# A constant term folded into a reduction: bond messages of a graph network on one core

## What was changed

The two product buffers get 17 instead of 16 places per sum. ScalarE copies the constant part from PSUM into the seventeenth place, in two activations of 64 elements per group. VectorE's two reductions sum 17 terms and write straight to `y32`; the separate add and the small buffer are gone. The constant's matmul comes first in a group on TensorE instead of last. ScalarE's program is interleaved with the message groups as the others' are: in the first pass each block's `turned_dst` comes after group 1 of the block before, and in the later passes the GRU activations are cut into `turned`, `gates` and `new` between the groups.

```diff
-        msum = work[:, 2 * SB + 1024:2 * SB + 1024 + P]
-        mprod = [alpha[:, 0:1024], work[:, 2 * SB:2 * SB + 1024]]
+        TERMS = BONDF + 1
+        mprod = [x_.rearrange("p (t i k) -> p t i k", t=2, k=TERMS)
+                 for x_ in (alpha[:, 0:64 * TERMS], work[:, 2 * SB:2 * SB + 64 * TERMS])]
...
             lhs = h[:, q * P:(q + 1) * P]
+            if m or b or q:
+                pe.wait_ge(mg_b, PB * EB * m + PB * b + 2 * q)
+            mm(ps[:, 7, 0:P], lhs, vb, start=True, stop=True).then_inc(mg_v, 1)
             for r in range(2):
...
-            pe.wait_ge(mg_y, QB * EB * m + QB * b + q + 1)
-            mm(ps[:, 7, 0:P], lhs, vb, start=True, stop=True).then_inc(mg_v, 1)
+
+        def msg_act_group(act, m, b, q):
+            act.wait_ge(mg_v, QB * EB * m + QB * b + q + 1)
+            for r in range(2):
+                if m or b or q:
+                    act.wait_ge(mg_rd, PB * EB * m + PB * b + 2 * q + r - 1)
+                nc.scalar.activation(mprod[r][:, :, :, BONDF],
+                                     ps[:, 7, 64 * r:64 * r + 64].rearrange("p (t i) -> p t i", t=2),
+                                     ACT.Identity).then_inc(mg_b, 1)
...
             for r in range(2):
                 dve.wait_ge(mg_mm, w + r + 1)
+                if m or b or q:
+                    dve.wait_ge(mg_rd, w + r - 1)
                 v.tensor_tensor(
-                    mprod[r].rearrange("p (t i k) -> p t i k", t=2, k=BONDF),
+                    mprod[r][:, :, :, 0:BONDF],
...
             for r in range(2):
                 dve.wait_ge(mg_pr, w + r + 3)
-                v.tensor_reduce(msum[:, r * 64:(r + 1) * 64],
-                                mprod[r].rearrange("p (u k) -> p u k", k=BONDF), AX.X, ALU.add).then_inc(mg_rd, 1)
-            dve.wait_ge(mg_v, u + 1)
-            dve.wait_ge(mg_rd, w + 2)
-            v.tensor_tensor(y32[:, :, bass.ds(b * BT + 4 * q, 4)].rearrange("p f t -> p t f"),
-                            msum.rearrange("p (t f) -> p t f", f=XF),
-                            ps[:, 7, 0:P].rearrange("p (t f) -> p t f", f=XF), ALU.add).then_inc(mg_y, 1)
-            dve.wait_ge(mg_y, u + 2)
+                dve.wait_ge(mg_b, w + r + 1)
+                v.tensor_reduce(y32[:, :, bass.ds(b * BT + 4 * q + 2 * r, 2)].rearrange("p f t -> p t f"),
+                                mprod[r], AX.X, ALU.add).then_inc(mg_rd, 1)
...
+            turned_dst(0)
+            for b in range(EB):
+                for q in range(QB):
+                    msg_act_group(act, 0, b, q)
+                    if q == 1 and b + 1 < EB:
+                        turned_dst(b + 1)
...
+                return parts(0) + parts(1) + [None]
+
+            dst_msg(act, gru, lambda b, slot, q: msg_act_group(act, m + 1, b, q))
```

More of the change, by code:

```diff
@@ L1744, in build @@
         ld_bond, ld_uw = sem("ld_bond"), sem("ld_uw")
-        mg_mm, mg_v, mg_pr, mg_rd, mg_y = (sem(f"mg_{n}") for n in ("mm", "v", "pr", "rd", "y"))
+        mg_mm, mg_v, mg_pr, mg_rd, mg_b = (sem(f"mg_{n}") for n in ("mm", "v", "pr", "rd", "b"))
         hq = [stage[:, s * SB:(s + 1) * SB] for s in range(2)]
-        msum = work[:, 2 * SB + 1024:2 * SB + 1024 + P]
-        mprod = [alpha[:, 0:1024], work[:, 2 * SB:2 * SB + 1024]]
+        TERMS = BONDF + 1
+        mprod = [x_.rearrange("p (t i k) -> p t i k", t=2, k=TERMS)
+                 for x_ in (alpha[:, 0:64 * TERMS], work[:, 2 * SB:2 * SB + 64 * TERMS])]
         uw4 = uw.rearrange("p (q c) -> p q c", q=4)
@@ L1767, in msg_dve_group @@
             w = PB * EB * m + PB * b + 2 * q
-            u = QB * EB * m + QB * b + q
             for r in range(2):
                 dve.wait_ge(mg_mm, w + r + 1)
+                if m or b or q:
+                    dve.wait_ge(mg_rd, w + r - 1)
                 v.tensor_tensor(
-                    mprod[r].rearrange("p (t i k) -> p t i k", t=2, k=BONDF),
+                    mprod[r][:, :, :, 0:BONDF],
                     ps[:, 3 + 2 * r:5 + 2 * r, :].rearrange("p t (i k) -> p t i k", k=BONDF),
@@ L1827, in start_act, with turned_dst @@
                     a(hs[:, b * SB + c:b * SB + c + n], ps[:, 2 * (b % 4) + p, 0:n], ACT.Identity).then_inc(i_hs, 1)
-            for b in range(EB):
+            def turned_dst(b):
                 for p, (c, n) in enumerate(PARTS):
@@ L1831, in start_act @@
                     a(hd[:, b * SB + c:b * SB + c + n], ps[:, p, 0:n], ACT.Identity).then_inc(i_hd, 1)
+            turned_dst(0)
[4 more added lines that the diff above has]
+                        turned_dst(b + 1)
         def start_dve(dve):
             dve.sem_inc(mg_pr, 2)
-            dve.sem_inc(mg_y, 1)
             dve.wait_ge(ld_bond, 16)
@@ L1840, in start_dve @@
                     msg_dve_group(dve, 0, b, q)
+            dve.wait_ge(mg_rd, PB * EB)
         ering = [stage[:, s * SB:(s + 1) * SB] for s in range(2)]
@@ L2114, in dst_act, with gru, parts, turned @@
             a = nc.scalar.activation
-            def body(b, half, slot):
-                for p, (c, n) in enumerate(PARTS):
+            def gru(b, half, slot):
+                def parts(p):
+                    c, n = PARTS[p]
                     w = 2 * EB * m + 2 * b + p
[L2119 to L2128, removed]
+                    def turned():
+                        act.wait_ge(s["tr"], w + 1)
+                        a(e_at[p], ps[:, 0, 0:n], ACT.Identity).then_inc(s["at"], 1)
+                    def gates():
+                        act.wait_ge(s["mm"], 4 * w + 1)
+                        a(e_r[p], ps[:, 0, 0:n], ACT.Sigmoid, bias=dcol(D_BR)).then_inc(s["rz"], 1)
+                        act.wait_ge(s["mm"], 4 * w + 2)
+                        a(e_z[p], ps[:, 1, 0:n], ACT.Sigmoid, bias=dcol(D_BZ)).then_inc(s["rz"], 1)
+                    def new():
+                        act.wait_ge(s["u"], w + 2)
+                        a(e_n[p], e_u[p], ACT.Tanh, bias=col(C_BIHN)).then_inc(s["n"], 1)
+                    return [turned, gates, new]
+                return parts(0) + parts(1) + [None]
+            dst_msg(act, gru, lambda b, slot, q: msg_act_group(act, m + 1, b, q))
         def dst_dve(dve, m):
@@ L2154, in dst_dve @@
             dst_msg(dve, gru, lambda b, slot, q: msg_dve_group(dve, m + 1, b, q))
+            dve.wait_ge(mg_rd, PB * EB * (m + 2))
         x1s = ag
```

## What the kernel has to compute

```python
edge_mats = (bond_features @ W_bond + b_bond).reshape(-1, d, d)   # d = 32
dst, nbr = pair_indices[:, 0], pair_indices[:, 1]
h = atom_features
for _ in range(4):
    msg = jnp.einsum('eij,ej->ei', edge_mats, h[nbr])
    agg = jax.ops.segment_sum(msg, dst, num_segments=n_atoms)
    h = _gru_cell(agg, h, W_ih, W_hh, b_ih, b_hh)
```

## The kernel as it stood

| what | value |
|---|---|
| time, median of 3 | 5084.49 us (5081.98 to 5084.51) |
| the profiled execution: its own time | 5081.7 us |
| the profiled execution: its span | 5079.6 us |
| VectorE (DVE) busy | 3565.5 us, 70% |
| TensorE (PE) busy | 3739.8 us, 74% |
| ScalarE (ACT) busy | 1623.2 us, 32% |
| GpSimd (POOL) busy | 3138.4 us, 62% |

### Profiler output for the unedited kernel

One profiled execution on the slowest core, in us unless ns is written; L12 is line 12 of the kernel. 1 busy time (PEld: TensorE's weight loads), 2 busy tenths in 40 slices (PEclk: granted clock), 3 DMA queues, 4 the chain that ended last, 5 costly groups with the idle time before them and its releaser, 6 DMA issues.

```text
span 5079.6 us, 40473 instructions
## 1 busy us (share of the span) xinstructions
PE 3739.8 (74%) x11390; PEld 1899.4 (37%) x11390; DVE 3565.5 (70%) x4357; ACT 1623.2 (32%) x2298; POOL 3138.4 (62%) x3159
## 2 busy tenths in 40 slices
PE   2699999747578872675788887787887888788650
PEld 2344444424243362442334333333333433333330
DVE  6666666159977713997577777798789689789840
ACT  0366666210066620003566665102111210311130
POOL 0477777774067777722777777763772775477176
PEclk9999999666589955567899998998998999899875
DMA  2122333432031153101211111301541551253000
GB/s 58 44 93 90 105 105 97 139 127 77 22 128 54 48 166 97 54 33 57 63 44 50 38 29 26 46 4 35 35 38 37 31 31 33 37 38 36 31 12 12
DMA packets 227191, 292.02 MB, mean 57 GB/s; under 512 B 93044, under 2 KB 160852, under 8 KB 222692
## 3 DMA queue, kind: packets, MB, share of 16 engines
q1 hardware_dynamic: 125460, 237.58, 13.9%
q0 software_dynamic: 101584, 52.75, 11.9%
HBM read 118.72 MB, written 139.27 MB: 51 GB/s over the span
## 4 chain that ended last, share of the span: by engine, by line
DVE 37%; PE 26%; POOL 15%; issue 14%; ACT 6%; DMA 2%; DVEq 1%; SPq 0%; ACTq 0%; POOLq 0%
PE ps L557 9%; DVE r L1778 8%; POOL r L2479 7%; POOL h_tab L2461 4%; POOL out L2461 4%; DVE alpha L1771 3%; DVE r L1171 3%; PE ps L1760 2%; DVE r L1209 2%; DVE stage L1180 2%; DVE r L1771 2%; DVE r L1695 2%; DVE r L1672 2%; PE ps L1157 2%; ACT r L1625 1%
## 5 line engine op out<-in xcount | busy, mean ns | idle before, releaser
L2479 POOL DMA_INDIRECT r<-agg_tab,small x588 | 569.3, 968 | 449.1 <-SPq L1884 251.7
L1760 PE MATMUL ps<-l,stage 128*128 128x512 f32 x1176 | 560.7, 621 | 108.9 <-DVE alpha L1771 108.9
L2453 POOL DMA_INDIRECT r<-x_tab,small x392 | 399.6, 1019 | 129.8 <-issue 128.4
L2479 POOL DMA_INDIRECT r<-x_in,small x392 | 397.6, 1014 | 127.2 <-issue 124.9
L1157 PE MATMUL ps<-wt,r 64*128 64x256 f32 x1568 | 362.6, 612 | 149.3 <-DVE stage L1180 125.9
L1546 PE MATMUL ps<-r,wt 128*128 128x512 f32 x496 | 293.4, 675 | 136.7 <-ACT r L1617 135.4
L2461 POOL DMA_INDIRECT h_tab<-r,small x196 | 208.7, 1065 | 261.6 <-ACTq L1359 199.4
L1760 PEld LDWEIGHTS ps<-l,stage 128*128 128x128 f32 x1176 | 224.1, 197 | 382.1 <-issue 250.1
L2461 POOL DMA_INDIRECT x_tab<-r,small x196 | 202.7, 1034 | 221.1 <-ACTq L1366 159.3
L1157 PEld LDWEIGHTS ps<-wt,r 64*128 64x128 f32 x1568 | 214.7, 294 | 295.9 <-DVE stage L1180 238.9
L1668 DVE TENSOR_TENSOR r<-r 128x512 f32<-128x512 f32 x248 | 172.0, 694 | 190.9 <-ACT r L1608 190.3
(11 more groups left out here) (368 smaller groups left out, 8642.3 us busy)
## 6 DMA issues: line engine op xcount, KB each, us to landing
h_tab<-r SPq DMA_DIRECT2D x49, 512.0 KB, 3.7
ht_dram<-r SPq DMA_DIRECT2D x14, 1792.0 KB, 6.1
r<-ht_dram SPq DMA_DIRECT2D x14, 1792.0 KB, 7.5
r<-x_in SPq DMA_DIRECT2D x49, 256.0 KB, 2.9
x_tab<-stage SPq DMA_DIRECT2D x49, 256.0 KB, 3.9
x1d_tab<-stage SPq DMA_DIRECT2D x49, 256.0 KB, 4.2
stage<-r SPq DMA_DIRECT2D x14, 896.0 KB, 4.9
r<-x1d_tab SPq DMA_DIRECT2D x49, 256.0 KB, 2.7
```

Of the source, the lines that this page charges most:

```text
L1760: t = mm(ps[:, 3 + 2 * r + j, :], lhs, uw4[:, 2 * r + j, :], start=True, stop=True)
L2453: nc.gpsimd.indirect_dma_start(rows(t), None, table, bass.IndirectOffsetOnAxis(ap=index(t), axis=0)).then_inc(done, 16)
L2479: nc.gpsimd.indirect_dma_start(rows(t), None, table, bass.IndirectOffsetOnAxis(ap=index(t), axis=0)).then_inc((got_even, got_odd)[t // BT ...
```

## Forecast, written ahead of the run

VectorE was taken to bound the message stage; 33 us from groups alone plus 86 us from overlapped blocks, about 120 us in all, gave 5084 - 120 = 4964 us, expected between 4,935 and 5,005.

## Measured

The edit saved 2.5% of the run time.

| | before | after |
|---|---|---|
| time, median | 5084.46 us (5081.98 to 5084.51) | 4951.99 us (4943.42 to 4969.65) |
| ratio | | 0.9745, 95% interval 0.9716 to 0.9775 |
| the profiled execution: own time, span | 5081.7, 5079.6 us | 4969.65, 4967.9 us |
| first multiply to start of the last scan, in the trace | 1561.3 us | 1443.7 us |

The changed kernel is 132.5 us faster by the medians. The spans of the two profiled executions are 111.7 us apart. Measured once more, later, beside the kernel before it took 4965.0 us against 5078.4, so 113.4 us (ratio 0.9776, 0.9759 to 0.9792).

The account below looks back on a forecast made before the run.

Parts of the forecast that it names:

- The bound: Message stage: VectorE bounds it, its multiplies, reductions and add forming one chain with a period of 5.13 us.
- The period of a group alone: Groups without GRU overlap: 2 x 1.13 + 2 x 1.20 = 4.66 us, 0.47 us less; 70 groups give 33 us.
- The overlapped blocks: 18 blocks with GRU work between message groups: 7 x (0.47 + 0.2) = 4.7 us a block, 18 x 4.8 = 86 us.
- the wait ahead of the add: Overlapped blocks: VectorE's wait before the add, 0.22 us on average, goes too; counted as 0.2 us a group.
- the slack behind the add: Overlapped blocks: some further slack after the add goes as well, offset by about as much VectorE waiting for TensorE; no size.
- TensorE's new waits: Overlapped blocks: TensorE, with gate matmuls in the same queue, makes VectorE wait about as much as the slack behind the add.
- Copies and matmul off the path: ScalarE's two 64-element copies per group and TensorE's constant matmul can run during the previous group's VectorE work; counted as no cost.
- strongest way to a slower kernel: Copies queued behind sigmoid or tanh on ScalarE hold reductions: 1.5 us for 147 groups, 220 us, about 5,180 us; slower 0.05.

## Afterwards

### Why the prediction was right

**The main cause.** The kernel became faster because VectorE no longer waits for a result that it has only just issued. Before, the add waited for the second reduction and the next multiply waited for the add, 196 times. With the add kept on VectorE and only its place changed, from right behind the reductions to behind the next group's first multiply, the messages took 1460.1 us instead of 1560.8: 101 of the 118 us that the change saved there. The fold itself, one term more in each sum instead of an add of its own, brought the other 16 us (1443.7).

**The bound.** The prediction took VectorE for the limit of the message stage, by its unbroken chain. For groups alone that held: in the changed kernel its instructions follow each other at 1.13 and 1.19 us with no gap. In the overlapped blocks, where the messages run between the instructions of the GRU update, it held only in part. There VectorE is busy 38.8 of 41.2 us in the changed kernel, and on the chain of waits TensorE's part of a block rose from 9.0 to 16.0 us, while VectorE's fell from 25.5 to 13.6.

**The period of a group alone.** Predicted were 2 x 1.13 + 2 x 1.20 = 4.66 us from the spacing of the instructions, not from their durations; it is 4.65. By the durations of the records, 2 x 1.22 + 2 x 1.28, it would have been 5.0, and most of the gain would not have been seen. The first pass gained 23.2 us where 49 x 0.47 = 23 were forecast, and the seven groups alone at the end of each later pass 3.3 us (37.9 to 34.6 us up to the scan), as forecast.

**The overlapped blocks.** Forecast were 4.8 us a block, measured 4.8 in the mean of the 18 (46.0 to 41.2). In part that is luck. The prediction counted 0.47 us a group, as for a group alone, and 0.2 us for the wait ahead of the add, and let the slack behind the add and TensorE's new waits cancel. In the 18 blocks VectorE's busy time fell by 0.33 us a group and its wait ahead of the add by 0.22, together 0.55 and not 0.67: the 0.47 already held the gaps around the add of a group alone, 0.09 and 0.03 us. The slack behind the add was worth 0.24 us a group, and TensorE's waits, which rose from 21.1 to 33.9 us in the 18 blocks, took only 0.10 of it back, so the two did not cancel, and the rest made up for the other error. The prediction's own sum came to 4.7 us a block where it multiplied 4.8. In all 118 us were saved in the messages against 120 forecast.

**Copies and matmul off the path.** The prediction's strongest way to a slower kernel was that ScalarE's copies, queued behind the GRU activations, would hold the reductions, at 1.5 us for each of the 147 groups of the later passes. Without the constant's matmul and the copies the messages took 4.7 us less, so all of it was worth at most 0.03 us for each of these groups: in the changed kernel's trace no reduction waits for a copy.

**The clock.** TensorE's granted clock was 0.98 in the first pass before and after, and the gain there was as forecast. In the overlapped blocks TensorE stood at its lower level (1.2 GHz) for 41 of 828 us before and for 3 of 742 us after. What that brought is not separated from the rest. At most, as an estimate, it is 20 us of the 86 saved in these blocks, half of the 41 us, if all of them had lain on the chain of waits; VectorE's waits for TensorE grew all the same.

**The measured 132.5 us.** The first measurement shows more than the messages gave. The message stretch of the changed kernel repeated to 0.2 us between two traces, and a second measurement beside the kernel before gave 113.4 us. In the first one, the two executions at 4943 and 4946 us had a mean granted TensorE clock of 0.866 and 0.865, the other two, at 4958 and 4970 us, 0.859. The first two have no trace; that the clock made the difference in the stages ahead of the messages, which the change does not touch, is likely but not shown.

**What a wait costs.** The Trainium skill, "VectorE: DVE Perf Modes", section "The DRAIN you can't avoid", reports eight copies that took the same time with a semaphore after each and with one at the end, and concludes that "the semaphore costs nothing extra here". The Trainium skill, "VectorE: DVE Perf Modes", section "Rules for kernel authors", advises for chained operations to minimize their number, not the semaphores. The runs here do not bear that out for this kernel: the same five VectorE instructions per group took 101 us less in all when six adds of seven no longer waited for the instruction right ahead, and one such wait added to the changed kernel, with no instruction added, cost 36 us.

### What to carry to other kernels

On an engine that sets the pace, look for instructions that wait for the one issued right ahead of them; each such wait costs what the spacing of independent instructions hides, here 0.1 to 0.3 us a time, and here one independent instruction between the two was enough to save it. Estimate from the distances between starts in a stretch without gaps, not from the durations of the records. When a gap is already part of a period that you subtract, do not count it again. When the engine gets faster, look at once for the next wait: with reductions another 0.06 us shorter only 2.8 of 6.4 us a later pass came through, the rest went into waits for TensorE.

### What the runs showed of the hardware

- A 128-element add of VectorE lasts 0.37 us in its record but holds the engine for only 0.21 us when nothing waits for it; behind the reductions that it depends on, the pair of waits around it raised its price to 0.60 us (1.73 from the last reduction to the next multiply, less 1.13 for the reduction).
- A wait for the engine's own last instruction cost 0.11 us a group alone, where only static addresses follow, and 0.25 us a group in the overlapped blocks, where register instructions compute the addresses behind it; that these are the reason is not shown by a run of its own. Single gaps behind the add went up to 0.7 us.
- Writing 64 sums with a stride of 784 bytes cost a reduction nothing: 1.12 to 1.13 us from start to start for 1,024 elements, as into a dense buffer.
